# A selective scan on eight cores: the last state's product and the place of W_out

## The chip, the cores and the metric

One Trainium2 chip, all 8 cores, each with its own half of one batch element's sequence; no core waits for another. The time is device microseconds of the slowest core, from runs of the whole program. The engines of a core are called TensorE (PE, with its weight loads as PEld), VectorE (DVE), ScalarE (ACT), GpSimd (POOL) and SyncE (SP, which issues transfers).

## What is computed

For x of 4 x 512 x 128, with xn = layernorm(x), the result is x + s * silu(f). Cut to what matters:

```
xz = xn @ W_in ; x_in, z = split(xz)
u = silu(causal_conv(x_in) + conv_b)              # 256 channels
B, C = split(u @ W_x)                             # 16 states each
dt = softplus(u @ W_dt + b_dt)
h_t[d,n] = exp(dt_t[d] * A[n]) * h_(t-1)[d,n] + dt_t[d] * u_t[d] * B_t[n]
y_t[d] = sum over n of h_t[d,n] * C_t[n]
s = ((y + u * D) * silu(z)) @ W_out
f = lowprec(gelu(lowprec(xn, w_fc, b_fc)), w_proj, b_proj)
```

`lowprec` rounds both operands: each block of 32 values along K shares an exponent, and the mantissas are rounded to 3 bits.

## The kernel before

A core computes 256 tokens (T) of one batch element; the first core of a pair has the first half, the second carries a state over from the 256 tokens ahead of its own, which it computes in closed form (the "carried" states, lines 872 to 886). Channels lie on partitions, in two halves j of 128, so that a state's h is a tile of 128 x 512 (`hs[:, n]`). All orders are written by hand: each engine has one stream, and semaphores tie them. TensorE's stream, waits included, runs strictly in order as it stands in the code.

The states: ScalarE makes the decay factors of state n into a PSUM bank (L453), VectorE runs the recurrence as one scan (L684), then h is multiplied by C and summed over states. The product with C is spread out: states 0 and 1 are scaled on ScalarE (L470), states 2 to 13 are multiplied on GpSimd (L366 makes its inputs, L375 to L387 the products; state 13 in two halves), state 14 on VectorE (L691). The sum over states is TensorE's: most states are turned by transposes that add up in the PSUM bank `Y_T` (`add_turned`, L919), which ScalarE copies into `yT` (L518). State 13 is added untransposed, half by half, by a product with the identity into bank `Y` (L1006), where u * D and states 0 and 1 already lie; then `yT` is turned back into the same bank (L1011), and `p_y` is raised.

VectorE multiplies `Y` by silu(z) (`yg`, L724), and TensorE multiplies `yg` by W_out (L1026) into two banks `O`, one for each 128 tokens. The gate, the residual and the store follow (L729, L732, L318, L523).

State 15 (`LAST`) goes around the sum. VectorE makes `CSZ` = silu(z) * C of that state (L714), multiplies h by it, half by half (L719), and TensorE multiplies the halves by W_out (L1021) into `O` ahead of `yg`'s four products, which then add.

The low-precision layer runs beside it. `turn_quantised` (L822) turns a matrix on TensorE and rounds it in the same bank, by adding and taking away a large number per block (`block_of`, `block_off`). w_proj is turned so (L945 to L947) and copied by ScalarE (L509); its place in TensorE's stream is behind the transposes of `hmg` (L940 to L943), the block maxima of the hidden layer, which VectorE makes between scans 4 and 5 (L699 to L705) and of which ScalarE copies the turned form (`hmgT`, L504). Behind both stand the turn of the carried state (`turn_left(1)`), of C (`ct`) and of state 0.

Names of the change: `s_hid` (the hidden layer is there, its PSUM banks are free), `s_hmg` (its maxima), `s_sz` (silu(z)), `s_c` (C of states 14 and 15 is in PSUM), `s_scan` (scans done), `s_yg_last` (halves of the last state's product), `s_csz` (CSZ).

Of the kernel before, what the change touches and what calls it, by code (L numbers as in the profile page):

```python
# [8 lines left out]
ALU = mybir.AluOpType  # L9
# [3 lines left out]
P = 128  # L13
DM = 128
DI = 256
NH = DI // P
# [4 lines left out]
KC = HID // P  # L21
QB = 32
M_BITS = 3
T = 256
TB = T // P
# [28 lines left out]


ACT_STATES = (0, 1)


C_PAIRS = ((14, 15),)
OWN_STATES = tuple(n for pair in C_PAIRS for n in pair)  # L60
# [1 line left out]
LAST = NS - 1  # L62
# [14 lines left out]
def build_program():  # L77
# [16 lines left out]
    with ctx:  # L94
        def sb(name, shape, dt=F32):
            return ctx.enter_context(nc.sbuf_tensor(name, shape, dt))

        def sem(name):
            return ctx.enter_context(nc.semaphore(name))
# [6 lines left out]
        wp = sb("wp_s", [P, HID])  # L106
# [11 lines left out]
        wout = wz[:, z_at["w_out"]].rearrange("p (h n) -> p h n", h=NH)  # L118
# [4 lines left out]
        ident = sb("ident", [P, P])  # L123
# [25 lines left out]
        mgT = sb("mgT", [P, 2 * P], BF16)  # L149
# [12 lines left out]
        sz = sb("sz", [P, NH, T])  # L162
# [19 lines left out]
        hs = sb("hs", [P, NS, NH, T])  # L182
        weighed = hs[:, :, :, :].rearrange("p n h t -> p n (h t)")
        yT = sb("yT", [P, TB, DI])
# [4 lines left out]
        ps = ctx.enter_context(nc.psum_tensor("ps", [P, 8, S], F32))  # L189
# [19 lines left out]
        s_b_rows, s_dtuT, s_lead_b = sem("s_b_rows"), sem("s_dtuT"), sem("s_lead_b")  # L209
        s_weighed, s_carried, s_scan, s_hc = (  # L210
            sem("s_weighed"), sem("s_carried"), sem("s_scan"), sem("s_hc"))
        s_csz, s_yg, s_yg_last, s_prod, s_res = (
            sem("s_csz"), sem("s_yg"), sem("s_yg_last"), sem("s_prod"), sem("s_res"))

        s_std, s_warm, s_xnT, s_xc_lead, s_xc_own = (
            sem("s_std"), sem("s_warm"), sem("s_xnT"), sem("s_xc_lead"), sem("s_xc_own"))
# [2 lines left out]
        s_decay, s_da, s_hid, s_hqT, s_sz, s_gate = (  # L219
            sem("s_decay"), sem("s_da"), sem("s_hid"), sem("s_hqT"), sem("s_sz"), sem("s_gate"))  # L220
# [7 lines left out]
        p_after, p_wqT, p_xqT, p_fc, p_state, p_left = (  # L228
            sem("p_after"), sem("p_wqT"), sem("p_xqT"), sem("p_fc"), sem("p_state"), sem("p_left"))
# [12 lines left out]
        W_FC_T, X_T, W_PROJ_T, HID_T = 1, 5, 5, (5, 7)  # L242
# [5 lines left out]
        OPEN, KEPT = len(DECAY_BANK), 3  # L248
        TURNED_BANK = 7
        C_BANK = 7  # L250
        Y_T, Y, Z, CSZ = 1, 3, 4, 6
        O = (4, 7)


# [16 lines left out]
        def halves(ap):  # L271
            return ap.rearrange("p (h s) -> p h s", h=NH)
# [7 lines left out]
        def c_at(n):  # L280
            i = next(pair for pair in C_PAIRS if n in pair).index(n)
            return ps[:, C_BANK, i * T:(i + 1) * T]

        def pair_of(n):
            return next(q for q, pair in enumerate(C_PAIRS) if n in pair)
# [241 lines left out]
        def _(v):  # L527
# [166 lines left out]
            for n in range(LAST):  # L694
# [11 lines left out]
                if n in WEIGH_OUT:  # L706
# [1 line left out]

            scan(LAST)

            v.wait_ge(s_sz, 1)
            v.wait_ge(s_c, pair_of(LAST) + 1)
            v.wait_ge(s_scan, LAST)
            v.tensor_tensor(halves(ps[:, CSZ, :]), sz[:, :, :], c_at(LAST).unsqueeze(1).broadcast_to([P, NH, T]),  # L714
                            ALU.mult).then_inc(s_csz, 1)
            v.wait_ge(s_csz, 1)
            v.wait_ge(s_scan, NS)
            for j in range(NH):
                v.tensor_tensor(hs[:, LAST, j, :], hs[:, LAST, j, :], ps[:, CSZ, j * T:(j + 1) * T],  # L719
                                ALU.mult).then_inc(s_yg_last, 1)  # L720

            v.wait_ge(p_y, 1)
            for j in range(NH):
                v.tensor_tensor(yg[:, j, :], sz[:, j, :], ps[:, Y, j * T:(j + 1) * T], ALU.mult).then_inc(s_yg, 1)  # L724
# [10 lines left out]
        def _(pe):  # L735
# [4 lines left out]
            def spread_column(dst, column, start):  # L740

                return pe.matmul(dst, column.broadcast_to([P, P]), ident[:, :], is_transpose=True, start=start, stop=False,  # L742
                                 skip_group_check=True)
# [6 lines left out]
            for k in range(TAPS):  # L750
                mm = spread_column(ps[:, TAPS_T, k * P:(k + 1) * P], taps[:, 0, k:k + 1], k == 0)
# [42 lines left out]
            for a in range(TB):  # L794
                for k in range(NH):
                    mm = pe.matmul(ps[:, DT_LEAD[a], 0:DTB], xc[:, k, a * P:(a + 1) * P], wdtb[:, k, :],  # L796
                                   start=False, stop=(k == NH - 1), skip_group_check=True)
# [11 lines left out]
            for j in range(NH):  # L809
                for k in range(NH):  # L810
                    mm = pe.matmul(ps[:, DT[j], 0:T], wdtb[:, k, j * P:(j + 1) * P], xc[:, k, own],  # L811
                                   start=(k == 0), stop=(k == NH - 1))
# [3 lines left out]
            for a in range(TB):  # L816
                for j in range(NH):
                    mm = pe.transpose(ps[:, XC_T, a * DI + j * P:a * DI + (j + 1) * P], xc[:, j, a * P:(a + 1) * P],
                                      ident[:, :])
            mm.then_inc(p_xcT, 1)  # L820

            def turn_quantised(tiles, steps):  # L822


                for i, (dst, srcs, c) in enumerate(tiles):
                    for k, src in enumerate(srcs):
                        pe.matmul(dst[:, k * P:(k + 1) * P], src, ident[:, :], is_transpose=True, start=(i == 0 and k == 0),
                                  stop=False, skip_group_check=True)
                for dst, srcs, c in tiles:
                    pe.matmul(dst, block_of[:, c * P:(c + 1) * P], steps, start=False, stop=False, skip_group_check=True)  # L830
                for dst, srcs, c in tiles:
                    mm = pe.matmul(dst, block_off[:, c * P:(c + 1) * P], steps, start=False, stop=True, skip_group_check=True)
                return mm
# [10 lines left out]
            for a in range(TB):  # L844
                for j in range(NH):
                    at = a * DI + j * P
                    mm = spread_column(ps[:, AFTER, at:at + P], first[:, j:j + 1], False)
# [5 lines left out]
            for c in range(KC):  # L853
                mm = pe.transpose(ps[:, W_FC_T, 0:HID // 2].bitcast(BF16)[:, c * P:(c + 1) * P], wq[:, c * P:(c + 1) * P],
                                  identb[:, :])
# [5 lines left out]
            for i, mg in enumerate((xmg, wpmg)):  # L861
                mm = pe.transpose(mgT_ps[:, i * P:(i + 1) * P], mg[:, :], identb[:, :])
# [18 lines left out]
            def turn_left(g):  # L881
                pe.wait_ge(s_left, g + 1)
                for j in range(NH):
                    mm = pe.transpose(ps[:, LEFT[g], j * GROUP:(j + 1) * GROUP],
                                      left[:, g, j * P:(j + 1) * P], ident[0:GROUP, 0:GROUP])
                mm.then_inc(p_left, 1)
# [50 lines left out]
                                  start=False, stop=False, skip_group_check=True)  # L937


            pe.wait_ge(s_hmg, 1)  # L940
            for a in range(TB):
                mm = pe.transpose(hmgT_ps[:, a * P:(a + 1) * P], hmg[:, a * (HID // QB):(a + 1) * (HID // QB)], identb[:, :])
            mm.then_inc(p_hmgT, 1)  # L943

            pe.wait_ge(s_hid, TB)  # L945
            turn_quantised([(ps[:, W_PROJ_T, c * P:(c + 1) * P], [wp[:, c * P:(c + 1) * P]], c) for c in range(KC)],
                           mgT[:, P:2 * P]).then_inc(p_wqT, 1)  # L947
            turn_left(1)

            pe.wait_ge(s_c_rows, 1)  # L950
# [1 line left out]
            for a in range(TB):  # L952
                mm = pe.transpose(ct_ps[:, a * 32:(a + 1) * 32], c_rows[0:32, a * P:(a + 1) * P], ident[0:32, 0:32])
# [12 lines left out]
            for j in range(NH):  # L966
                pe.matmul(ps[:, Y, j * T:(j + 1) * T], diag_d[:, j, :], xc[:, j, own], start=(j == 0), stop=False,
                          skip_group_check=True)
# [9 lines left out]
            for j in range(NH):  # L978
                mm = pe.matmul(ps[:, Z, j * T:(j + 1) * T], win_z[:, j * P:(j + 1) * P], xnT[:, PAD + T:PAD + S],
                               start=True, stop=True)  # L980
# [9 lines left out]
            for a in range(TB):  # L990
                dst = ps[:, FFN, a * DM:(a + 1) * DM]
                spread_column(dst, b_proj, True)
                for c in range(KC):
                    mm = pe.matmul(dst, hqT[:, c, a * P:(a + 1) * P], wqT[:, 1, c * P:(c + 1) * P], start=False,
                                   stop=(c == KC - 1), skip_group_check=True)
# [8 lines left out]
            for j in range(NH):  # L1004
                pe.wait_ge(s_hc_pool, POOL_TURNED + j + 1)
                pe.matmul(ps[:, Y, j * T:(j + 1) * T], ident[:, :], hs[:, POOL_STATES[-1], j, :], start=False, stop=False,  # L1006
                          skip_group_check=True)
            pe.wait_ge(s_yT, 1)
            for j in range(NH):
                for a in range(TB):  # L1010
                    mm = pe.matmul(ps[:, Y, j * T + a * P:j * T + (a + 1) * P], yT[:, a, j * P:(j + 1) * P], ident[:, :],  # L1011
                                   is_transpose=True, start=False, stop=(j == NH - 1 and a == TB - 1), skip_group_check=True)
            mm.then_inc(p_y, 1)


            pe.wait_ge(s_sz, 1)
            pe.wait_ge(s_csz, 1)
            for k in range(NH):
                pe.wait_ge(s_yg_last, k + 1)
                for a in range(TB):  # L1020
                    pe.matmul(ps[:, O[a], 0:DM], hs[:, LAST, k, a * P:(a + 1) * P], wout[:, k, :],  # L1021
                              start=(k == 0), stop=False)
            for k in range(NH):
                pe.wait_ge(s_yg, k + 1)
                for a in range(TB):
                    mm = pe.matmul(ps[:, O[a], 0:DM], yg[:, k, a * P:(a + 1) * P], wout[:, k, :],  # L1026
                                   start=False, stop=(k == NH - 1))
                    if k == NH - 1:
                        mm.then_inc(p_out, 1)

# [47 lines left out]
```

## Time and profile before

| | us |
|---|---|
| three runs | 59.86, 60.45, 60.49 (median 60.45) |
| the profiled execution | 59.97, span of its slowest core 58.2, of the eight 57.5 to 58.2 |
| TensorE busy (page) | 51.7, 89% of the span |
| VectorE, ScalarE, GpSimd busy (page) | 46.0, 41.9, 42.2 |
| granted TensorE clock | 0.991 to 1.000 on the eight cores |

The time of an execution is about 1.8 us more than the span from the first to the last instruction. All rows are of core 2, the slowest. TensorE's records are pipelined: one begins before the one ahead is drawn to its end, so that distances are read from start to start. An f32 product of the kind used here appears as two records, an f32 transpose as one.

### The profile page before, as it was taken

Reading aid. Unit: us, or ns where it says so; the run is one execution under the profiler, and the core shown is the slowest. Engines: PE = TensorE matmul, PEld = TensorE weight load, DVE = VectorE, ACT = ScalarE, POOL = GpSimd, SP = SyncE. Lnnn points to the kernel's source line nnn. Section 1 sums busy time; section 2 is a strip of 40 time slices with the busy share of each in tenths; the row PEclk is TensorE's granted clock in tenths of the full one; section 3 lists DMA queues with packets and bytes.
Section 4 is the critical chain, followed back from the end, with each engine's and each line's share of the span. In section 5 each row is a group of like instructions: output and inputs, shape, how many; then the busy total and the mean of one; then the engine's idle time right before and its main releaser. Section 6 shows DMA issues by size and latency. Waiting matters only on the chain.

```text
span 57.9 us, 1223 instructions; the slowest of 8 cores (57.5 to 58.2 us)
## 1 busy us (share of the span) xinstructions
PE 51.7 (89%) x313; PEld 36.3 (63%) x313; DVE 46.0 (79%) x85; ACT 41.9 (72%) x77; POOL 42.2 (73%) x37
## 2 busy tenths in 40 slices
PE   0899799989999998999999999599999899999800
PEld 0688588678888742434553444188888799769700
DVE  1056888876856999999989999899899799984460
ACT  0911675389478999999999999998997999550000
POOL 2800039953938999999999999999999999970000
PEclk9999999999999999999999999999999999999996
DMA  0360898800025555555003555555000000000003
GB/s 0 108 152 24 152 202 236 295 33 6 0 85 190 191 204 192 192 192 188 31 6 132 192 192 192 192 190 176 0 0 11 0 0 0 0 0 0 6 0 91
DMA packets 5526, 5.87 MB, mean 101 GB/s; under 512 B 528, under 2 KB 5008, under 8 KB 5520
## 3 DMA queue, kind: packets, MB, share of 16 engines
q1 hardware_dynamic: 5232, 5.72, 31.4%
q10 hardware_dynamic: 288, 0.08, 0.6%
q8 instruction: 2, 0.03, 0.2%
q14 instruction: 4, 0.03, 0.2%
HBM read 1.74 MB, written 0.13 MB: 32 GB/s over the span
## 4 chain that ended last, share of the span: by engine, by line
PE 46%; ACT 23%; DVE 14%; issue 12%; ACTq 0%; DVEq 0%
ACT decay L434 14%; DVE hs L684 8%; PE ps L919 8%; PE ps L773 6%; ACT ps L453 6%; PE ps L738 5%; PE ps L742 4%; PE ps L796 4%; PE ps L811 3%; PE ps L1006 2%; DVE ps L582 2%; PE ps L768 2%; ACT scaled L470 2%; PE ps L1026 2%; PE ps L802 1%
## 5 line engine op out<-in xcount | busy, mean ns | idle before, releaser
L684 DVE TENSOR_TENSOR_SCAN hs<-ps,dbu 128x512 f32<-128x512 f32 x16 | 18.4, 1205 | 0.6 <-DVE dbu L676 0.3
L366 POOL TENSOR_TENSOR dbu<-dtu,b_all 128x1024 f32<-128x1024 f32 x7 | 16.3, 2374 | 0.0
L876 PE MATMUL ps<-hs,lead_b 128*8 128x256 f32 x64 | 14.3, 379 | 0.2 <-DVE hs L658 0.2
L876 PEld LDWEIGHTS ps<-hs,lead_b 128*8 128x8 f32 x64 | 5.5, 90 | 8.4 <-issue 1.0
L453 ACT ACTIVATE ps<-dts,aneg 128x510 f32<-128x510 f32 x16 | 10.7, 680 | 0.0
L658 DVE TENSOR_TENSOR hs<-decay,ps 128x1024 f32<-128x1024 f32 (+1 forms) x9 | 9.4, 1102 | 0.1
L434 ACT ACTIVATE decay<-ps,aexp 128x512 f32<-128x512 f32 x16 | 9.4, 737 | 0.2 <-PE ps L742 0.2
L375 POOL TENSOR_TENSOR hs<-hs,c_all 128x1024 f32<-128x1024 f32 x4 | 9.3, 2378 | 0.0
L919 PE MATMUL ps<-ident,hs 128*128 128x128 f32 x48 | 5.9, 273 | 0.1
L919 PEld LDWEIGHTS ps<-ident,hs 128*128 128x128 f32 x48 | 5.3, 141 | 0.3 <-issue 0.3
L738 PE MATMUL ps<-warm 128*128 128x256 bf16 x15 | 3.4, 381 | 1.6 <-DVE warm L538 1.6
L340 POOL TENSOR_TENSOR diag_d<-ident,cols_s 128x128 f32<-128x128 f32 x2 | 0.8, 399 | 5.3 <-DVE xn L560 5.3
L773 PE MATMUL ps<-xnT,wk 128*128 128x256 f32 x16 | 3.9, 378 | 0.0
L742 PE MATMUL ps<-ident,cols_s 128*128 128x128 f32 x18 | 3.8, 342 | 0.0
L380 POOL TENSOR_TENSOR hs<-hs,c_all 128x512 f32<-128x512 f32 x3 | 3.8, 1288 | 0.0
L594 DVE SCALAR_TENSOR_TENSOR xc<-ps,cols_s,xc 128x256 f32<-128x256 f32 (+3 forms) x6 | 2.9, 483 | 0.6
L738 PEld LDWEIGHTS ps<-warm 128*128 128x128 bf16 x15 | 1.9, 132 | 2.2 <-issue 1.6
L773 PEld LDWEIGHTS ps<-xnT,wk 128*128 128x128 f32 x16 | 2.9, 189 | 0.4
L742 PEld LDWEIGHTS ps<-ident,cols_s 128*128 128x128 f32 x18 | 2.7, 174 | 0.6 <-issue 0.4
L360 POOL TENSOR_TENSOR dbu<-dtu,b_all 128x512 f32<-128x512 f32 x2 | 2.5, 1272 | 0.2 <-DMA b_all<-b_rows 0.2
L546 DVE BATCH_NORM_STATS2 stat<-xt 128x6 f32<-128x128 f32 x4 | 1.0, 283 | 1.9 <-DMA xt<-x_seq 1.9
L393 ACT ACT_TABLE_LOAD x1 | 1.3, 1283 | 1.6 <-DVE eps L539 1.6
(146 smaller groups left out, 96.1 us busy)
## 6 DMA issues: line engine op xcount, KB each, us to landing
b_all<-b_rows SPq DMA_DIRECT2D x16, 128.0 KB
c_all<-c_rows SPq DMA_DIRECT2D x14, 128.0 KB
wd_s<-wd SPq DMA_DIRECT2D x1, 528.0 KB, 6.2
xt<-x_seq SPq DMA_DIRECT2D x2, 128.0 KB, 2.8
wf_s<-wf SPq DMA_DIRECT2D x1, 256.0 KB, 3.9
wp_s<-wp SPq DMA_DIRECT2D x1, 256.0 KB, 6.4
wz_s<-wz SPq DMA_DIRECT2D x1, 256.0 KB, 6.6
win_s<-w_in SPq DMA_DIRECT2D x1, 128.0 KB, 3.4
```

Source lines behind the costliest of these rows:

```text
L366: pool.tensor_tensor(dbu[:, n, :, :], dtu[:, :, :].unsqueeze(1).broadcast_to([P, 2, NH, T]), b_all[:, n, :].unsqueeze(2).broadcast_to([P, ...
L375: pool.tensor_tensor(hs[:, both, :, :], hs[:, both, :, :], c_all[:, both, :].unsqueeze(2).broadcast_to([P, 2, NH, T]), ALU.mult).then_inc( ...
L380: pool.tensor_tensor(hs[:, n, :, :], hs[:, n, :, :], c_all[:, n, :].unsqueeze(1).broadcast_to([P, NH, T]), ALU.mult).then_inc(s_hc_pool, 1)
L434: act.activation(decay[:, n % E_SLOTS, :], ps[:, AFTER, :], ACT.Exp, scale=aexp[:, n:n + 1]).then_inc(s_decay, 1)
L453: act.activation(halves(ps[:, bank, :])[:, :, 1:T], dts[:, :, 1:T], ACT.Exp, scale=aneg[:, n:n + 1]).then_inc(s_da, 1)
L658: v.tensor_tensor(weighed[:, n:n + count, :], decay[:, slot:slot + count, :], ps[:, DTU, :].unsqueeze(1).broadcast_to([P, count, TB * DI]) ...
L684: v.tensor_tensor_scan(flat(hs[:, n, :, :]), ps[:, decay_bank(n), :], flat(dbu[:, n, :, :]), 0.0, ALU.mult, ALU.add).then_inc(s_scan, 1)
L738: pe.matmul(ps[:, CONV[1], 0:width], warm[:, 0:P], warm[:, 0:width], start=True, stop=True)
L742: return pe.matmul(dst, column.broadcast_to([P, P]), ident[:, :], is_transpose=True, start=start, stop=False, skip_group_check=True)
L773: mm = pe.matmul(ps[:, CONV[h], 0:T], wk[:, k, :], xnT[:, k + h * T:k + (h + 1) * T], start=(k == 0), stop=(k == TAPS - 1))
L876: mm = pe.matmul(ps[0:GROUP, STATE[g], 0:DI], lead_b[:, a, n * GROUP:(n + 1) * GROUP], weighed[:, n, a * DI:(a + 1) * DI], start=(n % GROU ...
L919: mm = pe.matmul(ps[:, Y_T, at:at + P], src[:, j, a * P:(a + 1) * P], ident[:, :], is_transpose=True, start=(first and a == 0 and j == 0), ...
```

## The change

The last state's h is multiplied by C alone, half by half, straight from the PSUM bank of C; CSZ, its bank and its semaphore go. The halves are added to bank `Y` by two products with the identity, behind the turned sum and ahead of `p_y`. The four products of the last state with W_out go, and `yg`'s first two start the banks `O`. VectorE's wait on `s_sz` stands behind the last state's product in place of ahead of CSZ. Apart from this, TensorE's turn of w_proj, with its wait on `s_hid`, moves ahead of the wait on `s_hmg` and the transposes of `hmg`.

```
-            v.wait_ge(s_sz, 1)
             v.wait_ge(s_c, pair_of(LAST) + 1)
-            v.wait_ge(s_scan, LAST)
-            v.tensor_tensor(halves(ps[:, CSZ, :]), sz[:, :, :], c_at(LAST).unsqueeze(1).broadcast_to([P, NH, T]),
-                            ALU.mult).then_inc(s_csz, 1)
-            v.wait_ge(s_csz, 1)
             v.wait_ge(s_scan, NS)
             for j in range(NH):
-                v.tensor_tensor(hs[:, LAST, j, :], hs[:, LAST, j, :], ps[:, CSZ, j * T:(j + 1) * T],
-                                ALU.mult).then_inc(s_yg_last, 1)
+                v.tensor_tensor(hs[:, LAST, j, :], hs[:, LAST, j, :], c_at(LAST), ALU.mult).then_inc(s_yg_last, 1)
+            v.wait_ge(s_sz, 1)
             v.wait_ge(p_y, 1)
...
+            pe.wait_ge(s_hid, TB)
+            turn_quantised([(ps[:, W_PROJ_T, c * P:(c + 1) * P], [wp[:, c * P:(c + 1) * P]], c) for c in range(KC)],
+                           mgT[:, P:2 * P]).then_inc(p_wqT, 1)
             pe.wait_ge(s_hmg, 1)
             for a in range(TB):
                 mm = pe.transpose(hmgT_ps[:, a * P:(a + 1) * P], hmg[:, a * (HID // QB):(a + 1) * (HID // QB)], identb[:, :])
             mm.then_inc(p_hmgT, 1)
-            pe.wait_ge(s_hid, TB)
-            turn_quantised([(ps[:, W_PROJ_T, c * P:(c + 1) * P], [wp[:, c * P:(c + 1) * P]], c) for c in range(KC)],
-                           mgT[:, P:2 * P]).then_inc(p_wqT, 1)
             turn_left(1)
...
             pe.wait_ge(s_yT, 1)
...
+            for j in range(NH):
+                pe.wait_ge(s_yg_last, j + 1)
+                mm = pe.matmul(ps[:, Y, j * T:(j + 1) * T], ident[:, :], hs[:, LAST, j, :], start=False, stop=(j == NH - 1),
+                               skip_group_check=True)
             mm.then_inc(p_y, 1)
             pe.wait_ge(s_sz, 1)
-            pe.wait_ge(s_csz, 1)
-            for k in range(NH):
-                pe.wait_ge(s_yg_last, k + 1)
-                for a in range(TB):
-                    pe.matmul(ps[:, O[a], 0:DM], hs[:, LAST, k, a * P:(a + 1) * P], wout[:, k, :],
-                              start=(k == 0), stop=False)
             for k in range(NH):
                 pe.wait_ge(s_yg, k + 1)
                 for a in range(TB):
                     mm = pe.matmul(ps[:, O[a], 0:DM], yg[:, k, a * P:(a + 1) * P], wout[:, k, :],
-                                   start=False, stop=(k == NH - 1))
+                                   start=(k == 0), stop=(k == NH - 1))
```

## Rows read from the trace of the kernel before

**Rows 1.** Timeline of GpSimd: start, length (us), line, operation, tiles, count

```profile
37.62 9.34 POOL L375 TENSOR_TENSOR hs<-hs,c_all 128x1024 f32<-128x1024 f32 x4
46.89 3.76 POOL L380 TENSOR_TENSOR hs<-hs,c_all 128x512 f32<-128x512 f32 x3
50.58 1.43 POOL L387 TENSOR_TENSOR hs<-hs,c_all 128x256 f32<-128x256 f32 x2
```

**Rows 2.** Timeline of VectorE at the end; in brackets idle time and its releaser

```profile
46.09 3.45 DVE L684 TENSOR_TENSOR_SCAN hs<-ps,dbu 128x512 f32<-128x512 f32 x3 [0.29 <-ACT ps L453]
...
50.25 1.22 DVE L684 TENSOR_TENSOR_SCAN hs<-ps,dbu 128x512 f32<-128x512 f32 x1
51.39 0.67 DVE L714 TENSOR_TENSOR ps<-sz,ps 128x512 f32<-128x512 f32 x1
52.23 0.75 DVE L719 TENSOR_TENSOR hs<-hs,ps 128x256 f32<-128x256 f32 x2 [0.17 <-DVE ps L714]
...
55.33 0.51 DVE L729 TENSOR_TENSOR prod<-gate,ps 128x128 f32<-128x128 f32 x2 [0.83 <-PE ps L1026]
```

**Rows 3.** The chain that ended last: start, length (us), engine, line; DVEq is VectorE's wait

```profile
10.56 1.73 PE ps L773 x8
...
52.16 0.67 PE ps L1006 x2
...
53.31 0.02 DVEq L722
53.33 0.41 issue
53.74 0.43 DVE yg L724
...
54.31 0.92 PE ps L1026 x6
...
55.28 0.04 issue
```

**Rows 4.** Timeline of TensorE, around the wait at 37 us and at the end

```profile
29.95 7.07 PE L876 MATMUL ps<-hs,lead_b 128*8 128x256 f32 x32
37.70 0.27 PE L942 MATMUL ps<-identb,hmg 128*16 128x128 bf16 x2 [0.67 <-DVE hmg L579]
37.90 0.66 PE L827 MATMUL ps<-ident,wp_s 128*128 128x128 f32 x4
...
38.93 0.29 PE L884 MATMUL ps<-ident,left 8*128 8x8 f32 x2
...
52.67 0.60 PE L1011 MATMUL ps<-ident,yT 128*128 128x128 f32 x4
53.11 1.06 PE L1021 MATMUL ps<-wz_s,hs 128*128 128x128 f32 x8
```

**Rows 5.** Timeline of ScalarE: the copies of the carried state, hmgT and yT

```profile
37.72 0.45 ACT L440 ACTIVATE left<-ps,cols_s 8x256 f32<-8x256 f32 x1
38.12 0.37 ACT L504 ACTIVATE hmgT<-ps 16x256 bf16<-16x256 bf16 x1
...
51.64 0.60 ACT L518 ACTIVATE yT<-ps 128x512 f32<-128x512 f32 x1 [1.40 <-PE ps L919]
```

**Rows 6.** Timeline of VectorE, 12.5 to 22 us: the block maxima of the weights

```profile
14.04 0.18 DVE L576 TENSOR_SCALAR ps<-ps 128x16 int32<-128x16 int32 x1 [0.51 <-DVE ps L582]
...
15.87 0.69 DVE L582 TENSOR_REDUCE ps<-wp_s 128x16 f32<-128x512 f32 x1
16.67 0.18 DVE L576 TENSOR_SCALAR ps<-ps 128x16 int32<-128x16 int32 x1
```

**Rows 7.** Transfers of 14.6 to 14.9 and of 54.3 to 54.6 us: packets, MB, share

```profile
q14 instruction: 1, 0.01, 10.7%
...
q14 instruction: 1, 0.01, 11.1%
```

**Rows 8.** Busy time by stretch: PE, PEld, DVE, ACT, POOL, granted clock, DMA

```profile
37.00:38.00 1.00, 0.33 (x4) 0.22 (x4) 0.84 (x3) 1.00 (x3) 1.00 (x2) 1.00 0.55 193
```

More of the change, by code:

```diff
@@ L211, in build_program @@
             sem("s_weighed"), sem("s_carried"), sem("s_scan"), sem("s_hc"))
-        s_csz, s_yg, s_yg_last, s_prod, s_res = (
-            sem("s_csz"), sem("s_yg"), sem("s_yg_last"), sem("s_prod"), sem("s_res"))
+        s_yg, s_yg_last, s_prod, s_res = sem("s_yg"), sem("s_yg_last"), sem("s_prod"), sem("s_res")
         s_std, s_warm, s_xnT, s_xc_lead, s_xc_own = (
@@ L250, in build_program @@
         C_BANK = 7
-        Y_T, Y, Z, CSZ = 1, 3, 4, 6
+        Y_T, Y, Z = 1, 3, 4
         O = (4, 7)
@@ L1010, in _ @@
                 for a in range(TB):
-                    mm = pe.matmul(ps[:, Y, j * T + a * P:j * T + (a + 1) * P], yT[:, a, j * P:(j + 1) * P], ident[:, :],
-                                   is_transpose=True, start=False, stop=(j == NH - 1 and a == TB - 1), skip_group_check=True)
+                    pe.matmul(ps[:, Y, j * T + a * P:j * T + (a + 1) * P], yT[:, a, j * P:(j + 1) * P], ident[:, :],
+                              is_transpose=True, start=False, stop=False, skip_group_check=True)
+            for j in range(NH):
+                pe.wait_ge(s_yg_last, j + 1)
+                mm = pe.matmul(ps[:, Y, j * T:(j + 1) * T], ident[:, :], hs[:, LAST, j, :], start=False, stop=(j == NH - 1),
+                               skip_group_check=True)
             mm.then_inc(p_y, 1)
             pe.wait_ge(s_sz, 1)
-            pe.wait_ge(s_csz, 1)
-            for k in range(NH):
-                pe.wait_ge(s_yg_last, k + 1)
-                for a in range(TB):
-                    pe.matmul(ps[:, O[a], 0:DM], hs[:, LAST, k, a * P:(a + 1) * P], wout[:, k, :],
-                              start=(k == 0), stop=False)
             for k in range(NH):
```

## The prediction

> **What bounds the kernel now.** I read the end first: the chain that ended last, from its last step backwards, then each engine's own timeline over the same stretch, to see which of the inputs of a step came last.
>
> GpSimd first [rows 1]. From 37.62 us its rows touch each other, and its last product with C (state 13, in two halves) ends at 50.58 + 1.43 = 52.01. Nothing in the change is ahead of it in its stream, and the scan that state 13 needs is the second of three that end at 46.09 + 3.45 = 49.54 [rows 2]. So 52.01 stays, and what matters is what comes after it.
>
> From there the chain [rows 3] is a staircase: state 13's second half is added on TensorE at 52.16; the turned sum over states (L1011) follows at 52.67 and its last transpose ends at 52.67 + 0.60 = 53.27 [rows 4]; VectorE is released at 53.33, and only 0.41 later, at 53.74, begins `yg`; TensorE begins L1026 at 54.31, and VectorE the gate product at 55.33, 0.05 after its release [rows 2, 3]. The rest (residual, store) is the same in both kernels.
>
> The last state is not on that staircase: VectorE scans it from 50.25, makes CSZ at 51.39, and has both halves of its product at 52.23 + 0.75 = 52.98 [rows 2]. TensorE multiplies them by W_out at 53.11 (L1021, eight records, 1.06) [rows 4], while VectorE is only getting to `yg`. The four products that the change deletes therefore cost nothing today. They fill a wait.
>
> The other place is 37.0 us. TensorE's products for the sixteen carried states end at 29.95 + 7.07 = 37.02, and it then stands idle 0.67 until `hmg` is there; the turn of w_proj begins at 37.90 and the next step at 38.93, so it takes 1.03 [rows 4].
>
> **The change, part by part.**
>
> *W_proj in the wait.* All its inputs are there (its bank is free when `hid` is done, which the `s_hid` wait says; `hmg` is made from `hid`, later). It can follow the state products directly. The rows of a group end with a drain that the next group doesn't wait for (L1011's end at 53.27, L1021's begin at 53.11: 0.16), so the turn begins at some 36.9 and hands over at 36.9 + 1.03 = 37.9; the two transposes of `hmg` then begin at 37.9 in place of 37.70. That is 0.2 later, with a drain that is waited for 0.35 later; these are the two ends. Everything behind them in TensorE's stream (the carried state's turn, C's turn, state 0) is up to 0.67 earlier.
>
> Who waits for the later one: ScalarE's copy `hmgT`, which begins at 38.12 while the copy before it runs to 37.72 + 0.45 = 38.17 [rows 5]. It would start at 38.12 + 0.15 to 0.3, and ScalarE's later exponentials with it. Who profits from the earlier ones: the copy of the turned w_proj is queued on ScalarE behind `hmgT` and one exponential, so it doesn't start earlier; the same is true of `ct` and the scaled states. So I book no gain. The loss of 0.15 to 0.3 travels through the exponentials, the scans and state 14's product to `yT`, which ScalarE now ends at 51.64 + 0.60 = 52.24 [rows 5]. With a hand-over of 0.14 (as from the end of the first `yg`, 53.74 + 0.43, to 54.31 [rows 3]) TensorE could use it at 52.38; it uses it at 52.67, held by state 13. The cover is 0.29. Value taken: 0; ends: a gain of 0.67 (all of the idle time) and a loss of 0.1.
>
> *The last state's product.* VectorE loses CSZ (0.67) and the hand-over of 0.17 behind it. The scan ends at 50.25 + 1.22 = 51.47; with the same hand-over the two halves run from 51.64 to 52.39, 0.6 earlier than now. No one was waiting for them, and nobody is: TensorE gets to them after L1011. Even 0.3 later from ScalarE they are there by 52.7, before 53.11. Taken: 0.
>
> *Two products on the path.* Their place is behind L1011 and ahead of `p_y`, so all of `yg` waits for them. They are 128x256 f32 with `ident` as weights, two records each. Such records follow each other at 1.73 / 8 = 0.216 [the L773 row of rows 3], so four give +0.87. Nothing lies beside it: VectorE, ScalarE and GpSimd are all through. The ends: 0.67 x 2 = 1.34 if each pays what L1006's second product shows, which began with a stop [rows 3], and 0.87 for a stream without a stop. L1011's records run right into L1021 today (53.11 is before 53.27), so I take the stream.
>
> *Four W_out products less.* Taken: 0, from above: they end by 53.11 + 1.06 = 54.17, and L1026 begins at 54.31, 0.14 behind the first `yg`, which is a plain hand-over.
>
> *The 0.41 ahead of `yg`.* This decides between "same" and "slower". VectorE's wait on `p_y` is over at 53.33, yet `yg` begins at 53.74; behind the wait on `p_out` the same gap is 0.05 (55.28 to 55.33) [rows 2, 3]. One earlier step shows it too: between the maximum of w_fc and its rounding at 14.04 VectorE idles 0.51, where the same pair for w_proj has 0.11 (15.87 + 0.69 to 16.67) [rows 6]. In both cases a packet of an instruction queue follows: one between 14.6 and 14.9 and one between 54.3 and 54.6, 0.6 to 0.9 behind [rows 7]. And when every operation and every wait that the code gives VectorE is counted, from that rounding (L576) to the first `yg` (L724) it is 128. So I read the 0.41 as VectorE stepping into a new block of its program.
>
> The change takes three instructions out ahead of `yg`: the wait on scan 14, CSZ itself, and the wait on `s_csz` (the wait on `s_sz` moves, but stays ahead). The step then falls three instructions later: `yg`, `yg`, the wait on the gate, and, as first of the new block, the wait on `p_out`. It is then spent while VectorE waits 0.83 for L1026 anyway [rows 2]. So `yg` begins 0.06 + 0.05 behind TensorE's end (53.27 to the release at 53.33, and the gap of the gate product) in place of 0.47: a gain of 0.36. Ends: 0 (the gap stays) and 0.41.
>
> The Trainium skill (Runtime: NRT & Kernel Launch, Instruction fetch mechanics) states that an engine's program is refilled in blocks of 256 instructions, and that crossing one is mostly hidden. By that rule the 0.41 would not be code loading, would not move with three instructions, and the sum would be that of the first rival below. The rows speak against it, with 128 between two like gaps and a packet behind each.
>
> **Sum.** 0 (w_proj) + 0.87 (two products) - 0.36 (the gap) = +0.50 us. Against the profiled execution's own 59.97 that is 60.47. Its clock was full and its time is near the lowest of the runs shown (59.86, 60.45, 60.49); the four together have a mean of 60.19. From there the forecast is 60.7, against the median of 60.45 it would be 60.95. The change is +0.8%, within the 1% that a measurement of this kernel can tell from nothing.
>
> **Rivals.**
>
> *The gap stays on the path (slower).* If the 0.41 belongs to the wait on `p_y`, or the block's edge lies elsewhere than I count, only +0.87 is left: 60.84 on the profiled execution's scale, 61.1 on mine, +1.4%. For it: I have two such gaps, no more. Against: both have their packet, and the count fits exactly. It decides as soon as more than some 0.2 of the gap is left, since +0.6 is 1%. Chance 0.22.
>
> *The idle time saved reaches the end.* If TensorE, not ScalarE, sets the pace from 37 to 45 us, 0.67 comes off: -0.17, 60.0 on my scale. For it: TensorE is the busiest engine of the page. Against: GpSimd's end at 52.01 doesn't hang on it at all. Even so it would have to take place together with an earlier GpSimd to count. Chance 0.10.
>
> *TensorE's clock falls.* With L1021 gone TensorE stands idle from the end of the new products to L1026, some 0.7. If it then came back at 1.2 GHz, L1026's 0.92 [rows 3] would double: +0.50 + 0.92, 61.6. Against: in the microsecond from 37 to 38 it was busy a third, with an idle stretch of 0.67, and the granted clock was 1.00 [rows 8]. [...] Chance 0.05.
>
> *The change doesn't get what it needs in time.* The new products would wait for VectorE if the last product were more than 53.11 - 52.39 = 0.7 later. The scans hang on ScalarE, which I have 0.15 to 0.3 later; beyond that each 0.1 would cost 0.1. With 0.3 past the cover it is +0.8, 61.0. Chance 0.08.
>
> **How the numbers follow.** The forecast has 0.55, its own range 60.3 to 61.0 (the two scales of the runs). The range of eight in ten goes from 60.0 (the saved idle time) to 61.4 (the gap stays, on the scale of the median: 60.45 + 0.87 = 61.3). Left out are the fallen clock and what is left of the second rival, about 0.1 together with the runs' scatter. Slower by over 1%: a third of the forecast's cases, since +0.8% is close to the bound (0.18), most of the first rival (0.18), the clock (0.05), part of the last (0.04): 0.45. Faster by over 1%: only where the second rival meets scatter: 0.05. Same: 0.50.
>
> **What the profile after would show.** W_proj: no idle time of TensorE at 37 us, the `hmg` transposes 0.2 to 0.35 later, `hmgT` on ScalarE up to 0.3 later, and L1011 still at 52.67 behind GpSimd's 52.01. The products: two rows of 128x256 behind L1011, 0.87 from the first's start to the last's successor. The gap: `yg` 0.1 behind the end of TensorE, not 0.47, and the instruction packet later than `yg` by more than now, with VectorE idle ahead of the gate product. I would be wrong if L1011 moved by more than 0.1, if the new products took over 1.0, or if `yg` kept its 0.4.

## The result and the profile after

The kernel after takes 61.1 us (median of five runs, 61.07 to 61.36) against 60.45 (59.86 to 60.76, five runs): a ratio of 1.0173, 95% interval 1.0133 to 1.0213. The ratio, here and below, is taken over the fast runs of each kernel, as are the means of the table, so it isn't the quotient of the two medians (1.011). The kernel after is slower; the forecast was 60.7 us and no change that can be told. The profiled execution took 61.07 us, with a span of 58.5 us on the slowest core (58.1 to 58.5 on the eight); before, 59.97 and 58.2.

The rows are those of core 2, which is the slowest again. The lines of the code stand two to eight lower than before: L385 was L387, L717 was L724, L1004 was L1011, L1018 was L1026; L1009 is new. First the timeline of GpSimd, which answers to [rows 1]:

```profile
50.42 1.43 POOL L385 TENSOR_TENSOR hs<-hs,c_all 128x256 f32<-128x256 f32 x2
```

GpSimd is through at 50.42 + 1.43 = 51.85, where before it was through at 52.01. The whole end lies 0.16 us earlier on this core, so a row is earlier or later only when it is counted from GpSimd's end. The timeline of TensorE, for [rows 4]:

```profile
36.76 0.66 PE L820 MATMUL ps<-ident,wp_s 128*128 128x128 f32 x4
...
37.79 0.28 PE L939 MATMUL ps<-identb,hmg 128*16 128x128 bf16 x2
...
41.53 0.63 PE L820 MATMUL ps<-ident,hid 128*128 128x128 f32 x4 [0.58 <-ACT scaled L468]
...
52.50 0.60 PE L1004 MATMUL ps<-ident,yT 128*128 128x128 f32 x4
52.94 1.03 PE L1009 MATMUL ps<-hs,ident 128*128 128x256 f32 x4
54.64 1.13 PE L1018 MATMUL ps<-wz_s,yg 128*128 128x128 f32 x8 [0.67 <-DVE yg L717]
```

The idle time at 37 us is gone and comes back at 41.53, where TensorE waits 0.58 for a scaled state of ScalarE. L1004 begins 0.65 behind GpSimd's end (0.66 before). The transposes of `hmg` start 14.06 ahead of GpSimd's end, before 14.31: 0.25 later. ScalarE, for [rows 5], follows: counted in the same way, `hmgT` is 0.26 later and `yT` 0.15.

```profile
37.52 0.45 ACT L438 ACTIVATE left<-ps,cols_s 8x256 f32<-8x256 f32 x1
38.22 0.37 ACT L502 ACTIVATE hmgT<-ps 16x256 bf16<-16x256 bf16 x1 [0.25 <-PE ps L939]
...
51.63 0.60 ACT L516 ACTIVATE yT<-ps 128x512 f32<-128x512 f32 x1 [1.40 <-PE ps L912]
```

In the timeline of VectorE, for [rows 2], one of the scans waits 0.48 for ScalarE in place of 0.29, and at the end VectorE waits 1.77 for the new products:

```profile
46.08 3.45 DVE L682 TENSOR_TENSOR_SCAN hs<-ps,dbu 128x512 f32<-128x512 f32 x3 [0.48 <-ACT ps L451]
...
50.24 1.22 DVE L682 TENSOR_TENSOR_SCAN hs<-ps,dbu 128x512 f32<-128x512 f32 x1
51.55 0.75 DVE L712 TENSOR_TENSOR hs<-hs,ps 128x256 f32<-128x256 f32 x2
54.07 0.75 DVE L717 TENSOR_TENSOR yg<-sz,ps 128x256 f32<-128x256 f32 x2 [1.77 <-PE ps L1009]
55.66 0.50 DVE L722 TENSOR_TENSOR prod<-gate,ps 128x128 f32<-128x128 f32 x2 [0.83 <-PE ps L1018]
```

The chain that ended last, for [rows 3]:

```profile
51.99 0.67 PE ps L999 x2
52.66 0.44 PE ps L1004 x4
53.10 0.88 PE ps L1009 x4
53.98 0.03 issue
54.01 0.02 DVEq L715
54.03 0.04 issue
54.07 0.43 DVE yg L717
```

The two products are 0.88 of the chain. Behind VectorE's wait the "issue" piece is 0.04, where it was 0.41. From GpSimd's end to the start of `yg` it is 54.07 - 51.85 = 2.22, before 53.74 - 52.01 = 1.73: +0.49. The program packet of VectorE, for [rows 7], now comes between 54.8 and 55.8, later than `yg`'s start by 1.2 and not 0.7, and the granted clock stays full behind TensorE's 0.67 of idle time (busy time by stretch, the columns of [rows 8]):

```profile
q14 instruction: 1, 0.01, 2.9%
```

```profile
54.60:55.80 1.20, 1.13 (x8) 0.97 (x8) 0.37 (x2) 0.00 (x0) 0.00 (x0) 1.00 0.02 7
```

So within the span the change costs half a microsecond, as the sum had it. The time went up by 1.1 us in the profiled execution. The rest lies behind the span: time less span was 59.97 - 58.18 = 1.79 and is 61.07 - 58.51 = 2.56. Behind the end of the span one transfer is left, on queue q8. Here are the transfers from 58.8 to 61.8 us (GB/s in 40 slices of 0.075 us, then the queue with its packets, MB and share of the time of 16 DMA engines), first of the kernel before, core 3, then of the kernel after, core 6:

```profile
GB/s 0 0 0 218 0 0 0 0 0 0 0 0 0 0 0 0 0 0 0 0 0 0 0 0 0 0 0 0 0 0 0 0 0 0 0 0 0 0 0 0
...
q8 instruction: 1, 0.02, 2.9%
```

```profile
GB/s 0 0 0 0 0 0 0 0 0 0 0 0 0 0 0 0 0 0 218 0 0 0 0 0 0 0 0 0 0 0 0 0 0 0 0 0 0 0 0 0
...
q8 instruction: 1, 0.02, 2.8%
```

It is one packet of 16 KB of some engine's program, the third of its queue. It starts in slice 4 (59.06 us on that core) and in slice 19 (60.20); 2.9% and 2.8% of 16 engines' 3 us are some 1.4 and 1.35 us, and it ends at 60.46 and at 61.56. These two cores have the latest end of the eight. Take the measured time from it: 60.46 - 59.97 = 0.49, and 61.56 - 61.07 = 0.49. It is the same 0.49 (once 0.48) in the eight profiled executions of this study in which the end of this packet is the last event recorded by more than 0.1 us: before, after, e1 to e4, e8 and e14. Counted from the latest start of the packet instead, the same eight differences lie anywhere from 0.39 to 0.86: what the time follows is the end of the packet, not its start. The 0.49 itself isn't explained, since the trace doesn't show where the measured time begins and ends. On each core the packet starts 1.2 to 1.8 us behind the end of the span before, and 1.7 to 2.0 after; most cores are at the lower end of each, 0.5 apart.

### The profile page after: what moved, and what is told of

Same layout as the page of the kernel before. It is cut to its first block, busy times and chain, and to the rows that moved or that the text cites. A ratio compares the mean times of both kernels' runs of the same rounds, so it can differ in the third digit from the quotient of the medians.

```text
span 58.5 us, 1210 instructions; the slowest of 8 cores (58.1 to 58.5 us)
## 1 busy us (share of the span) xinstructions
PE 51.7 (88%) x308; PEld 36.1 (62%) x309; DVE 45.3 (78%) x84; ACT 41.9 (72%) x77; POOL 42.3 (72%) x37
## 4 chain that ended last, share of the span: by engine, by line
PE 76%; DVE 8%; issue 6%; ACT 5%; ACTq 0%; DVEq 0%
PE ps L869 21%; PE ps L912 8%; PE ps L735 6%; PE ps L766 6%; PE ps L731 4%; DVE hs L656 4%; PE ps L789 3%; PE ps L804 3%; PE ps L820 2%; PE ps L999 2%; PE ps L761 2%; ACT scaled L468 2%; PE ps L928 2%; PE ps L1018 2%; PE ps L1009 2%
```

## The experiments

All ratios are to the kernel before on the same chip, with 95% intervals. "Span" is the mean over the timed runs of the slowest core's span, "behind" the mean of time less span. "PE" and "DVE" are the numbers of instructions that the compiled program lists for TensorE and VectorE, and "packet" is the start of the third 16 KB packet, counted from the end of the span of the same core.

| run | ratio | span | behind | PE | DVE | packet |
|---|---|---|---|---|---|---|
| before | 1 | 58.31 | 1.88 | 338 | 202 | +1.2 to +1.8 |
| e1_after_again | 1.0185 (1.0145 to 1.0225) | 58.78 | 2.50 | 335 | 199 | +1.7 to +2.1 |
| e2_wproj_only | 0.9992 (0.9963 to 1.0021) | 58.28 | 1.90 | 338 | 202 | +1.1 to +1.3 |
| e3_last_only | 1.0186 (1.0146 to 1.0225) | 58.87 | 2.45 | 335 | 199 | +1.7 to +1.8 |
| e4_edge_moved | 0.9933 (0.9906 to 0.9961) | 57.95 | 1.86 | 338 | 199 | +1.2 to +1.7 |
| e5_after_pe9 | 1.0116 (1.0059 to 1.0173) | 59.36 | 1.55 | 344 | 199 | -3.1 to -2.5 |
| e6_before_pe_less9 | 0.9991 (0.9962 to 1.0021) | 58.27 | 1.84 | 329 | 202 | none |
| e7_edge_pe30 | 1.0009 (0.9982 to 1.0036) | 58.62 | 1.62 | 368 | 199 | -3.1 to -2.5 |
| e12_after_pe_less8 | 1.0103 (1.0073 to 1.0133) | 58.88 | 1.81 | 327 | 199 | none |
| e10_after_pe4 | 1.0189 (1.0141 to 1.0237) | 59.72 | 1.54 | 339 | 199 | -3.0 to -2.5 |
| e9_edge_pe_less9 | 0.9927 (0.9901 to 0.9953) | 57.88 | 1.82 | 329 | 199 | none |
| e8_after_dve3 | 1.0171 (1.0138 to 1.0204) | 58.80 | 2.35 | 335 | 202 | +1.7 to +1.8 |
| e13_after_pe3 | 1.0075 (1.0037 to 1.0112) | 58.81 | 1.76 | 338 | 199 | +0.9 to +1.0 |
| e14_before_pe_less3 | 1.0095 (1.0060 to 1.0129) | 58.34 | 2.43 | 335 | 202 | +1.7 to +2.1 |

**The kernel after once more, and each half of the change alone.** `e1_after_again` has no edit. `e2_wproj_only` is the kernel before with only the turn of w_proj moved (its edit stands below), `e3_last_only` the kernel after with that move taken back:

```
+            pe.wait_ge(s_hid, TB)
+            turn_quantised([...w_proj...]).then_inc(p_wqT, 1)
             pe.wait_ge(s_hmg, 1)
             ...
-            pe.wait_ge(s_hid, TB)
-            turn_quantised([...w_proj...]).then_inc(p_wqT, 1)
```

> The changed kernel again, beside the kernel before on the same chip. The profile after shows what the sum said: from GpSimd's end to yg 1.73 us before, 2.22 after, +0.49. The measured ratio of 1.017 is +1.0 us. Theory A (scatter of executions and of the cores' starts): the change is +0.5 us, the ratio lies near 1.008 this time. Theory B (a cost that the chain of one core doesn't show, around the span or in the start of the cores): again 1.014 to 1.02.

> The kernel before with only the turn of w_proj moved ahead of the transposes of hmg. Theory A: same within 0.1 us; hmgT on ScalarE 0.3 later against GpSimd's end, the scan behind it waits 0.2 longer, the sum over states still waits for GpSimd; ratio 0.998 to 1.003. Theory B, if the hidden cost is here: +0.4 to +0.5 us, 1.007 or more. A gain of up to 0.67 us would show that TensorE sets the pace there.

> The changed kernel with the turn of w_proj put back behind the transposes of hmg: only the last state's product and its place are changed. Theory A: +0.5 us, the two products +0.87 and the gap ahead of yg gone, -0.36; ratio near 1.008. Theory B, if the hidden cost is here: +0.9 to +1.0 us.

Measured: 61.29, 60.21 and 61.30 us. The turn of w_proj is worth nothing, within 0.4%; all of the cost comes with the last state's part of the change. Half of it is in the span (58.31 to 58.78 and 58.87), half behind it (1.9 to 2.5).

**VectorE's gap by itself.** The kernel before with three waits of VectorE left out that others already cover; the work is the same, but what follows in its program comes three instructions earlier:

```
-                v.wait_ge(s_carried, n // GROUP + 1)
+                if n != LAST:
+                    v.wait_ge(s_carried, n // GROUP + 1)
...
-            v.wait_ge(s_c, pair_of(LAST) + 1)
-            v.wait_ge(s_scan, LAST)
```

> The kernel before with three waits of VectorE taken out ahead of yg that earlier waits of the same engine make needless (C of states 14 and 15, scan 14, the carried state's second half for scan 15). Nothing else changes. If the 0.41 us ahead of yg is VectorE stepping into a new block of 128 instructions, the step now falls on the wait on p_out, yg begins 0.1 behind TensorE's last transpose in place of 0.47, and the time falls by 0.36 us (ratio 0.994). If the gap belongs to the wait on p_y itself, yg stays 0.47 behind and the time is the same.

Measured: 59.87 us, 0.9933 (0.9906 to 0.9961), 0.4 us less. In its timeline and chain (core 4) `yg` follows TensorE's turned sum without the gap, and the last state's products with W_out (L1020), hidden in the kernel before, now run on the path for a while:

```profile
53.14 0.75 DVE L723 TENSOR_TENSOR yg<-sz,ps 128x256 f32<-128x256 f32 x2 [0.40 <-PE ps L1010]
```

```profile
52.59 0.44 PE ps L1010 x4
53.03 0.89 PE ps L1020 x8
53.92 0.70 PE ps L1025 x6
```

So the 0.41 was no part of the wait on `p_y`; it was the place of that wait in the program. Three waits less move it off `yg`, as the prediction's count of 128 instructions had it; to the very instruction no run shows the edge.

**TensorE's stream longer, and shorter.** Waits that are fulfilled long before, put at the end of TensorE's stream: nine in the kernel after (`e5_after_pe9`), thirty in the kernel of the last experiment (`e7_edge_pe30`). And the kernel before with nine waits of TensorE left out that others already cover (`e6_before_pe_less9`):

```
+            for _ in range(9):
+                pe.wait_ge(s_ones, 1)
```

```
-            pe.wait_ge(s_ct, 1)
-            pe.wait_ge(s_sz, 1)
-            pe.wait_ge(s_csz, 1)
... (and six of the waits in loops on s_scan, s_hc_pool and s_scaled)
```

> The changed kernel with nine waits that are long fulfilled at the end of TensorE's stream, so that it is as long as before (722 instructions; the change made it 713). Theory C: the half microsecond that the time gained outside the span is TensorE's next block of its program. In the kernel before a third packet of its instruction queue shows behind the end (at 59.4 us), in the changed one none; with the nine waits the packet is back, time less span falls from 2.45 to 1.9 us, and the ratio to the kernel before falls from 1.0185 to 1.008 to 1.010. If the cost outside the span is something else (the semaphore and the bank that went, the order of the end), the ratio stays at 1.018.

> The kernel before with nine needless waits taken out of TensorE's stream behind its second block (713 instructions, as in the changed kernel); the work is the same. Theory C: the span is as before within 0.1 us, but the time less the span grows by 0.5 us, no third packet shows, and the ratio is 1.008. If the cost outside the span belongs to the changed work, the ratio is 1.000 or a little less.

> The kernel with VectorE's edge moved (three waits less, 59.87 us) with 30 fulfilled waits at the end of TensorE's stream, while it has nothing to do (752 instructions). Theory C says that the place of the third block counts: it comes 30 instructions earlier than in the kernel before. If that step is hidden there already, nothing changes (ratio 0.993); if half of it still shows, the time falls by up to 0.4 us (0.987). If the waits themselves cost time at the end, it rises.

Measured: 60.94 us (1.0116), 60.12 (0.9991), 60.19 (1.0009). These expectations counted an f32 product as four instructions (before 722, after 713); by that count `e6` had the length of the kernel after and should have been as slow behind its span. It was not, and this count is dropped: the order of all runs follows the program's own list, the table's column PE, in which a product is one instruction. The expectation of `e5` was wrong, too, in that the kernel after has no third packet: it has one, at 60.26 us on core 2. The ratio of `e5` comes out near what was expected, but in another way. What the three runs did show is what the packet does. In `e6` there is none on any core, and time less span is 1.84. In `e5` and `e7` it comes some 2.5 to 3 us ahead of the end of the span; time less span falls by 0.95 and 0.24 against the kernels they are made from, but the output's stores, with which it now coincides, take longer, and the span grows by 0.58 and 0.67. `e10` below shows that most plainly.

**After with a shorter and a longer stream, and VectorE's length.** `e12_after_pe_less8` is the kernel after without eight covered waits of TensorE (those of `e6`, as far as the kernel after has them). `e10_after_pe4` has four fulfilled waits at the end of TensorE's stream, `e8_after_dve3` three at the end of VectorE's. `e9_edge_pe_less9` is `e4` and `e6` together.

> The kernel after, with 8 waits of TensorE left out that other waits already cover; the work is the same. Theory A (TensorE's program packet): the execution's time ends with the third 16 KB packet of TensorE's program, which in the kernel after comes about 1.75 us behind the end of the span and 0.5 us later than before; a stream that is still shorter never reaches the point that fetches it, as in the kernel before with 9 waits fewer, where no such packet is recorded. Then the time is the span + 1.85, about 60.6 us, ratio 1.006 to 1.010, and no third packet. Theory B (the changed work costs the half microsecond behind the span): 61.2 to 61.3 us, ratio 1.018. Theory C (VectorE's stream, 199 instead of 202 instructions, costs it): 1.018 as well.

> The kernel after, with four waits that are fulfilled long before at the end of TensorE's stream. Theory A: the packet is fetched earlier than in the kernel after, near 1.2 us behind the end of the span, where it is in the kernel before, or ahead of that; the time is the span + 1.9, about 60.7 us, ratio 1.007 to 1.012. Theories B and C: nothing changes, 61.2 to 61.3 us, ratio 1.018.

> The kernel before, with three waits of VectorE and nine of TensorE left out that other waits already cover: the work of the kernel before in streams as short as those of the kernel after. Theory A: no third packet, the time is the span (57.95 as with the three waits alone) + 1.85, 59.8 us, ratio 0.990 to 0.996. If short streams as such cost the half microsecond, whatever the packet does: 60.3 us, ratio 1.001.

> The kernel after, with three fulfilled waits at the end of VectorE's stream, which brings it back to 202 instructions. Theory C: time less span falls from 2.5 to 1.9, 60.7 us, ratio 1.009. Theories A and B: nothing, 61.2 to 61.3 us, ratio 1.018.

Measured: 60.75 us (1.0103), 61.36 (1.0189), 59.73 (0.9927), 61.29 (1.0171). The kernel after without the packet keeps its span (58.88, was 58.78) and loses 0.7 behind it, with the same work; the transfers of its slowest core (core 0) from 58.8 to 61.8 us are empty:

```profile
DMA packets 0, 0.00 MB, mean 0 GB/s; under 512 B 0, under 2 KB 0, under 8 KB 0
```

VectorE's length does nothing here (`e8`: 2.35 behind, as after). `e9` is the fastest kernel of the study with `e4`, which it doesn't differ from beyond the intervals. The expectation for `e10` missed in the time: four waits are too many, the packet jumps ahead of the end of the span at once, and the time doesn't fall. Its transfers from 53 to 61 us show the packet on q8 beside the slower stores (the last figure is us from issue to landing; after has 1.6):

```profile
q8 instruction: 1, 0.02, 1.0%
...
out<-res SPq DMA_DIRECT2D x1, 64.0 KB, 2.7
out<-res ACTq DMA_DIRECT2D x1, 64.0 KB, 2.7
```

**Work and length crossed.** The last two runs give each kernel the other's length on TensorE. `e13_after_pe3` is the kernel after with three fulfilled waits at the end (338, as before); `e14_before_pe_less3` is the kernel before without three covered waits (335, as after):

```
-            pe.wait_ge(s_ct, 1)
...
-            pe.wait_ge(s_sz, 1)
-            pe.wait_ge(s_csz, 1)
```

> The kernel after, with three fulfilled waits at the end of TensorE's stream: 338 instructions of the program on TensorE, as in the kernel before (after has 335). Theory A, with the places seen so far (338 instructions: the third packet 1.2 us behind the end of the span; 335: 1.7 us; 339: ahead of the end of the span, in the way of the output's stores; 329 or less: none): the packet is back at 1.1 to 1.3 us behind the end of the span, the time is the span + 1.9, 60.6 to 60.7 us, ratio 1.007 to 1.011. Theory B (the changed work costs the half microsecond): 61.2 to 61.3 us, ratio 1.018.

> The kernel before, with three waits of TensorE left out that other waits already cover: 335 instructions on TensorE, as in the kernel after; the work is that of the kernel before. Theory A: the third packet moves from 1.2 to 1.7 us behind the end of the span, the span stays, and the time rises to 60.7 us, ratio 1.006 to 1.010, though the kernel does less. Theory B: 60.2 us, ratio 1.000.

Measured: 60.59 us (1.0075, 1.0037 to 1.0112) and 60.85 (1.0095, 1.0060 to 1.0129). Three waits more make the kernel after 0.7 us faster; three waits less make the kernel before 0.6 us slower. Neither changes the span of the kernel it is made from by more than 0.03. So it isn't the number of added waits that costs, either: at the end of TensorE's stream three added 0.03 to the span, four (`e10`) 0.94, nine 0.58 and thirty 0.67. The transfers of 58.8 to 61.8 us, `e13` (core 5, whose span ends at 58.66) and `e14` (core 4, at 58.52):

```profile
GB/s 0 0 0 0 0 0 0 0 0 0 218 0 0 0 0 0 0 0 0 0 0 0 0 0 0 0 0 0 0 0 0 0 0 0 0 0 0 0 0 0
...
q8 instruction: 1, 0.02, 2.0%
```

```profile
GB/s 0 0 0 0 0 0 0 0 0 0 0 0 0 0 0 0 0 0 0 0 218 0 0 0 0 0 0 0 0 0 0 0 0 0 0 0 0 0 0 0
...
q8 instruction: 1, 0.02, 2.3%
```

The packet starts in slice 11 (59.56) and in slice 21 (60.37). In `e13` its latest end, 60.64 on core 3, is only 0.36 above the measured 60.28: there the packet no longer sets the time. VectorE's gap stays with VectorE's program: in the chain of `e14`, whose VectorE is that of before, it is there.

```profile
53.63 0.02 DVEq L722
53.66 0.41 issue
54.07 0.43 DVE yg L724
```

The second half microsecond therefore doesn't belong to the changed work: it goes with three instructions of TensorE's stream, in either kernel. That the queue's packets are TensorE's program is read from this, that the place of the third follows TensorE's length and not VectorE's (`e8`).

## Why the prediction missed

Point by point, by its own steps:

- *W_proj in the wait, 0.* Right: 0.9992 alone. So were its pieces, counted from GpSimd's end: the `hmg` transposes 0.25 later (0.2 to 0.35 was said), `hmgT` 0.26 (0.15 to 0.3), and of that 0.15 reached `yT`, inside the cover of 0.29. `e2` shows the same: its GpSimd ends at 52.01 as in the kernel before, its transposes start at 37.94 (before 37.70) and its `hmgT` at 38.37 (before 38.12). The saved idle time went into a wait for ScalarE (0.58 at 41.53), so that no gain was to be booked.
- *The last state's product, 0.* Right: both halves are there at 51.55 + 0.75 = 52.30, ahead of 53.10.
- *Two products on the path, +0.87.* Right: 0.88 in the chain, as a stream.
- *Four W_out products less, 0.* Right for these two kernels. With VectorE's gap gone and the old work (`e4`) part of them comes on the path.
- *The gap ahead of `yg`, -0.36.* Right: `yg` follows the end of TensorE's chain by 0.09 (53.98 to 54.07) in place of 0.47, -0.38; `e4` shows the same gap by itself, with 0.36 off the span (58.31 to 57.95). The Trainium skill (Runtime: NRT & Kernel Launch, Instruction fetch mechanics) has such a crossing mostly hidden. Here it was not: it fell on the path, and three waits less took it off.
- *The sum, +0.50.* Right for the span: +0.49 from GpSimd's end to `yg` in the profile, 58.31 to 58.78 over the timed runs. `e4` and `e1`, both without the gap, lie 0.83 apart in span, which is the price of the two products (0.87 in the sum).
- *"Against the profiled execution's own 59.97 that is 60.47."* This step failed. It adds the sum to a whole time, and so takes what lies around the span, 1.8 us, for a constant. It grew by 0.5 to 0.6 (1.88 before, 2.36 over the five runs of the result and 2.50 over those of `e1`). The prediction counted VectorE's instructions to find the edge of a block of its program, and never counted TensorE's: two products and a wait less make 335 of 338. The third packet of its program used to start 1.2 us behind the span on most cores and cost next to nothing there (time less span is 1.88 with it, and 1.84 in `e6` without it); now it starts 1.7 us behind the span, and the execution waits for its end.

The forecast's own range ended at 61.0, 0.1 short; the range of eight in ten held 61.1 only because the first rival, whose figure this was, lay in it. That rival didn't take place: its 0.41 is gone from the chain. Its figure came out all the same, by chance, so the time alone would have confirmed a mechanism that the profile denies. TensorE's clock didn't fall (1.00 [rows 8] and 1.00 after), and the last state's halves were never late.

What stays open is why the packet starts at just these places. The steps seen, on most cores, are none at 329 or fewer, +1.7 at 335, +0.9 to +1.2 at 338, and -2.5 to -3 at 339 or more. A point of the program at a fixed number of instructions, that the end of the stream passes as it grows, would fit these; it is a guess, no run shows the point itself. Also open is which event ends the time when there is no late packet.

## What to carry to other kernels

Split a time into the span and what lies around it before explaining a difference, and compare both; an edit of a few instructions can change the second without touching the first. When a difference is about half a microsecond, cross work and program length, as with `e13` and `e14`: fulfilled waits at the end of a stream, or covered waits left out, change the one and not the other. Covered waits (those that an earlier wait of the same engine already fulfils) are worth leaving out where a gap like VectorE's 0.41 lies on the path (0.9933 for three), but each such edit is to be measured, since it moves all that stands behind it in the program.

## What the runs showed of the hardware

- A 16 KB packet of TensorE's program that starts after the last instruction still counts: in eight executions the measured time was its end less 0.49 us (once 0.48), whatever the span.
- It takes 0.9 to 1.4 us. Three instructions more or less on TensorE moved it by 0.5 to 0.7 us behind the span; one more (338 to 339, `e13` to `e10`) moved it by 3.4 to 4 us, to ahead of the end of the span.
- There it is no gain: the stores of 64 KB then landed 2.4 to 2.7 us after their issue in place of 1.6, on the slowest cores of `e5`, `e7` and `e10`, and the spans grew by 0.6 to 0.9 us, while 0.2 to 1.0 fell away behind them.
- What reads as VectorE's step into a new block of its program cost 0.41 us when it fell on `yg`, the last thing on the path (before, `e14`), and nothing that shows when it fell into a wait of 0.8 us (after, `e4`).
